# Row scores of a causal attention as four column tiles of 32 queries, with maxima taken block by block

**Profiler page.** How to read it: one execution, slowest core, us unless ns; L and a number is a source line. 1 busy time by engine, 2 the same in 40 slices (tenths; PEclk the granted TensorE clock), 3 DMA queues, 4 the chain that set the end, 5 groups by cost and what they waited for, 6 DMA issues and landing times.

```text
span 332.7 us, 5087 instructions
## 1 busy us (share of the span) xinstructions
PE 322.1 (97%) x1909; PEld 154.2 (46%) x1909; DVE 223.9 (67%) x376; ACT 162.9 (49%) x284; POOL 102.0 (31%) x137
## 2 busy tenths in 40 slices
PE   7999999998999999899999999999999999999995
PEld 2545444444554455454445445544554454434441
DVE  4679974996455765886787677767876875752114
ACT  1536278767533333664456445544655464453420
POOL 4110003848444444332223222311332232222220
PEclk9999999999999999999999999999999999999999
DMA  7951000263100000010111011101101110000003
GB/s 252 385 213 34 32 32 33 84 186 110 34 0 3 0 0 4 0 48 6 49 50 40 13 49 51 32 20 49 49 21 33 49 44 8 34 4 32 34 33 126
DMA packets 16825, 18.94 MB, mean 57 GB/s; under 512 B 3969, under 2 KB 13185, under 8 KB 16801
## 3 DMA queue, kind: packets, MB, share of 16 engines
q1 hardware_dynamic: 15984, 18.06, 16.7%
q10 hardware_dynamic: 816, 0.56, 0.5%
HBM read 13.23 MB, written 5.37 MB: 56 GB/s over the span
## 4 chain that ended last, share of the span: by engine, by line
PE 79%; DVE 10%; issue 3%; ACT 2%; DMA 2%; SPq 2%; POOL 0%; POOLq 0%; DVEq 0%; ACTq 0%
PE ps L851 16%; PE ps L882 10%; PE ps L942 10%; PE ps L909 9%; PE ps L931 9%; PE ps L785 8%; PE ps L959 6%; DVE negm L685 5%; PE ps L905 4%; PE ps L791 2%; SPq L243 2%; DMA x_sb<-x 1%; DVE xnT L715 1%; PE ps L776 1%; PE ps L868 1%
## 5 line engine op out<-in xcount | busy, mean ns | idle before, releaser
L685 DVE TENSOR_REDUCE negm<-ps 128x4 f32<-128x1024 f32 (+2 forms) x96 | 98.9, 1041 | 23.8 <-PE ps L909 23.8
L851 PE MATMUL ps<-xhl,mgu 128*128 128x512 f16 (+1 forms) x352 | 78.9, 379 | 0.0
L503 ACT ACTIVATE mgu<-ps 128x512 f32<-128x512 f32 x80 | 47.3, 597 | 43.5 <-PE ps L931 42.1
L503 ACT ACTIVATE early<-ps 128x512 f32<-128x512 f32 x80 | 47.3, 597 | 42.6 <-PE ps L931 41.2
L931 PE MATMUL ps<-raw,kstack 98*128 98x512 bf16 x160 | 59.9, 381 | 0.1
L909 PE MATMUL ps<-kstack,raw 96*128 96x256 bf16 (+3 forms) x256 | 56.2, 299 | 0.0
L882 PE MATMUL ps<-mdT,hbuf 128*128 128x512 f16 (+1 forms) x176 | 52.5, 379 | 0.0
L851 PEld LDWEIGHTS ps<-xhl,mgu 128*128 128x128 f16 (+1 forms) x352 | 34.5, 99 | 38.5 <-issue 0.6
L905 PE MATMUL ps<-maskq,identb 128*128 128x128 bf16 (+2 forms) x176 | 42.9, 244 | 1.6 <-DVE negm L685 1.3
L344 POOL TENSOR_SCALAR_AFFINE_SELECT mgu<-mgu 128x512 f32<-128x512 f32 x32 | 20.3, 635 | 65.8 <-ACT mgu L503 65.6
L344 POOL TENSOR_SCALAR_AFFINE_SELECT early<-early 128x512 f32<-128x512 f32 x32 | 20.3, 634 | 64.9 <-ACT early L503 64.7
(11 more groups left out here) (92 smaller groups left out, 305.7 us busy)
## 6 DMA issues: line engine op xcount, KB each, us to landing
raw<-q_parts SPq DMA_DIRECT2D x96, 64.0 KB, 2.3
q_parts<-hbuf SPq DMA_DIRECT2D x8, 256.0 KB, 2.3
out<-x_sb SPq DMA_DIRECT2D x8, 256.0 KB, 2.0
early<-wqT SPq DMA_DIRECT2D x1, 1024.0 KB, 7.7
x_sb<-x SPq DMA_DIRECT2D x2, 512.0 KB, 12.2
wo_sb<-woT SPq DMA_DIRECT2D x1, 1024.0 KB, 16.0
q_parts<-hbuf SPq DMA_DIRECT2D x8, 128.0 KB, 1.7
raw<-wg SPq DMA_DIRECT2D x1, 680.0 KB, 9.3
```

Of the source, the lines that this page charges most:

```text
L503: nc.scalar.activation(dst, ps[:, 4 + s % 2, :].rearrange("p (h q) -> p h q", h=GH), ACT.Exp, scale=float(HD) ** -0.5).then_inc(exp_ready, 1)
L685: nc.vector.tensor_reduce(negm[:, g % 2, heads[0]:heads[-1] + 1, t], src, axis=AX.X, op=ALU.max, negate=True).then_inc(rows_used, 1)
L851: last = nc.tensor.matmul(ps[0:rows, bank, :], w[:, c, m * P:m * P + rows], xh[:, c, t], start=c == 0 and h == 0, stop=c == DC - 1 and h == 1)
```

**Old kernel.**

| quantity | value |
|---|---|
| median of 3 runs | 334.38 us (334.33 to 334.42) |
| profiled execution | 334.44 us, span 332.7 us |
| TensorE matmul (PE) busy | 322.1 us, 97% of the span, 1909 instructions |
| TensorE weight load (PEld) | 154.2 us, 46%, overlaps PE |
| VectorE (DVE) busy | 223.9 us, 67%, 376 instructions |
| ScalarE (ACT) busy | 162.9 us, 49% |
| row-score matmuls, L909 | x256, 56.2 us busy |
| mask matmuls, L905 | x176, 42.9 us busy |
| maxima, L685 on VectorE | x96, 98.9 us busy |
| TensorE waiting for maxima at L905, 120 to 320 us | 1.3 us |
| window 210 to 230 us | PE busy 19.73 us, DVE 15.37 us, granted clock 1.00 |

**Computes.**

```python
q = (xn @ wq_w.T + wq_b).reshape(b, t, 32, 16)
k = (xn @ wk_w.T + wk_b).reshape(b, t, 1, 16)
v = (xn @ wv_w.T + wv_b).reshape(b, t, 1, 16)
scores = einsum('bqhd,bkd->bhqk', q, k[:, :, 0]) / sqrt(16)
scores = where(tril(ones((t, t))), scores, -inf)
attn = einsum('bhqk,bkd->bqhd', softmax(scores), v[:, :, 0])
x = x + attn.reshape(b, t, 512) @ wo_w.T + wo_b + ffn(xn)
# ffn(xn) = down(silu(gate(xn)) * up(xn)), hidden size 1360, ternary weights
```

**Patch.** A unit is now a list of blocks of 32 queries. For one block the four heads are four matmuls whose weights are 32 columns wide; they write to partitions 0 to 31, 32 to 63 and so on of the same bank columns, with keys up to the block's own end. The causal mask is added by one matmul per block, of 32 columns, with the weights `pick`, which repeat an identity of 32 four times. A block has a reduction of its own. The maxima then lie as 16 columns (one per block) with head and query on partitions, and the store and load through DRAM are reordered to that. The diff, cut to its core:

```diff
--- before.py
+++ after.py
@@ -42,7 +42,10 @@
 PW = GH * sum(WIDTH)
 DIAG = [s for s, (kc, t) in enumerate(BLOCKS) if kc == t]
 
-UNITS = [(1, (0, 1, 2, 3), 2), (0, (0, 1, 2, 3), 4), (2, (0, 1), 1), (2, (2, 3), 1), (3, (0, 1), 1), (3, (2, 3), 1)]
+QB = 32
+NQ = T // QB
+UNITS = [((0, 0, 0), (1, 0, QB), (2, 0, 3 * QB), (3, 0, 6 * QB), (4, 0, 10 * QB), (5, 1, 0), (6, 1, 6 * QB)), ((7, 0, 0),),
+         ((8, 0, 0), (9, 1, 0)), ((10, 0, 0), (11, 1, 0)), ((12, 0, 0), (13, 1, 0)), ((14, 0, 0), (15, 1, 0))]
 NU = len(UNITS)
 UNIT_AT = {0: 0, 2: 1, 3: 2, 5: 3, 7: 4, 9: 5}
 
@@ -156,15 +159,16 @@
         identf = sb("identf", [P, P])
         ident16 = sb("ident16", [P, P], FP16)
         identb = sb("identb", [P, P], BF16)
-        maskq = sb("maskq", [P, P], BF16)
-        negm = sb("negm", [P, 2, GH, TT])
-        mparts = sb("mparts", [P, 2, 2, GH * TT], BF16)
-        mrows = sb("mrows", [2 * GH * TT, 2, P], BF16)
+        pick = sb("pick", [QB, GH, QB], BF16)
+        maskq = sb("maskq", [QB, QB], BF16)
+        negm = sb("negm", [P, 2, NQ])
+        mparts = sb("mparts", [P, 2, 2, NQ], BF16)
+        mrows = sb("mrows", [2 * NQ, 2, P], BF16)
         rden = sb("rden", [P, 2, NB])
         ps = ctx.enter_context(nc.psum_tensor("ps", [P, 8, 512], FP32))
         q_dram = nc.dram_tensor("q_parts", [3, D, TOK], BF16, kind="Internal").ap()
 
-        m_dram = nc.dram_tensor("minus_maxima", [NG, 2 * GH * TT, P], BF16, kind="Internal").ap()
+        m_dram = nc.dram_tensor("minus_maxima", [NG, GH, 2, T], BF16, kind="Internal").ap()
 
 
         x_ld = [sem(f"x_ld{i}") for i in range(max(LOADED) + 1)]
@@ -247,10 +251,11 @@
 
             def load_maxima(g):
                 sp.wait_ge(mt_read, g + 1)
-                sp.dma_start(m_dram[g], mrows[:, g % 2, :]).then_inc(mrow_st[g % 2], 16)
+                sp.dma_start(m_dram[g].rearrange("h r (s q) -> (r s) h q", q=QB),
+                             mrows[:, g % 2, :].rearrange("s (h q) -> s h q", h=GH)).then_inc(mrow_st[g % 2], 16)
                 sp.wait_ge(mrow_st[g % 2], 16 * (g // 2 + 1))
-                sp.dma_start(qstack[BANDS:ROWS, (g % SLOTS) * GW:(g % SLOTS + 1) * GW],
-                             m_dram[g].rearrange("(r s) q -> r (s q)", r=2)).then_inc(mrow_ld[g % 2], 16)
+                sp.dma_start(qstack[BANDS:ROWS, (g % SLOTS) * GW:(g % SLOTS + 1) * GW].rearrange("r (h x) -> r h x", h=GH),
+                             m_dram[g].rearrange("h r x -> r h x")).then_inc(mrow_ld[g % 2], 16)
 
             out_t = out.rearrange("(n p) d -> p n d", p=P)
 
@@ -289,19 +294,22 @@
 
         @block.gpsimd
         def _(pool):
-            for m in (identf, ident16, identb, maskq):
+            for m in (identf, ident16, identb, pick, maskq):
                 nc.gpsimd.memset(m[:], 0.0).then_inc(filled, 1)
             nc.gpsimd.memset(ones[:], 1.0).then_inc(filled, 1)
             nc.gpsimd.memset(half[:], -0.5).then_inc(filled, 1)
             nc.gpsimd.memset(v_sb[:, :, HD:VW], 1.0).then_inc(filled, 1)
-            pool.wait_ge(filled, 7)
+            pool.wait_ge(filled, 8)
             nc.gpsimd.memset(kstack[BANDS:ROWS, :], 1.0).then_inc(filled, 1)
-            pool.wait_ge(filled, 8)
+            pool.wait_ge(filled, 9)
             for m in (identf, ident16, identb):
                 nc.gpsimd.affine_select(out=m[:], in_=m[:], compare_op=ALU.not_equal, fill=1.0, base=0,
                                         pattern=[[-1, P]], channel_multiplier=1).then_inc(consts, 1)
+            nc.gpsimd.affine_select(out=pick[:], in_=pick[:], compare_op=ALU.not_equal, fill=1.0, base=0,
+                                    pattern=[[0, GH], [-1, QB]], channel_multiplier=1).then_inc(consts, 1)
             nc.gpsimd.affine_select(out=maskq[:], in_=maskq[:], compare_op=ALU.is_ge, fill=MASKED, base=0,
-                                    pattern=[[-1, P]], channel_multiplier=1).then_inc(consts, 1)
+                                    pattern=[[-1, QB]], channel_multiplier=1).then_inc(consts, 1)
+
             def rsqrt(t):
                 pool.wait_ge(vare_ready, t.stop)
                 nc.gpsimd.tensor_tensor(rstd[:, t], vare[:, t], half[:, t], ALU.pow).then_inc(rstd_ready, t.stop - t.start)
@@ -673,23 +681,17 @@
                 nc.vector.tensor_tensor(x_sb[:, t, :], ps[:, bank, :], x_sb[:, t, :], ALU.add).then_inc(y_ready, 1)
 
             def maxima(g, n):
-                t, heads, per = UNITS[n]
-                keys = (t + 1) * P
-                bank = 4 * (g < EARLY) + 2 * (n % 2)
-                banks = slice(bank, bank + len(heads) // per)
                 dve.wait_ge(rows_ready, NU * g + n + 1)
-                if t < 2:
-                    src = ps[:, banks, 0:per * keys].rearrange("p b (h k) -> p (b h) k", h=per)
-                else:
-                    src = ps[:, banks, 0:keys]
-                nc.vector.tensor_reduce(negm[:, g % 2, heads[0]:heads[-1] + 1, t], src, axis=AX.X, op=ALU.max,
-                                        negate=True).then_inc(rows_used, 1)
+                for a, at, col in UNITS[n]:
+                    bank, keys = 4 * (g < EARLY) + 2 * (n % 2) + at, QB * (a + 1)
+                    last = nc.vector.tensor_reduce(negm[:, g % 2, a:a + 1], ps[:, bank, col:col + keys], axis=AX.X, op=ALU.max, negate=True)
+                last.then_inc(rows_used, 1)
 
             def split_maxima(g):
                 dve.wait_ge(rows_used, NU * (g + 1))
                 if g >= 2:
                     dve.wait_ge(mt_ready, g - 1)
-                flat = negm[:, g % 2].rearrange("p h t -> p (h t)")
+                flat = negm[:, g % 2]
                 nc.vector.tensor_copy(mparts[:, g % 2, 0, :], flat).then_inc(m1_ready, 1)
                 dve.wait_ge(m1_ready, g + 1)
                 nc.vector.tensor_tensor(mparts[:, g % 2, 1, :], flat, mparts[:, g % 2, 0, :],
@@ -699,7 +701,7 @@
                 dve.wait_ge(mt_ready, g + 1)
                 if g >= 2:
                     dve.wait_ge(mrow_st[g % 2], 16 * (g // 2))
-                nc.vector.tensor_copy(mrows[:, g % 2, :], ps[0:2 * GH * TT, 4 * (g + 1 < EARLY) + 3, 0:P // 2].bitcast(BF16)).then_inc(mt_read, 1)
+                nc.vector.tensor_copy(mrows[:, g % 2, :], ps[0:2 * NQ, 4 * (g + 1 < EARLY) + 3, 0:P // 2].bitcast(BF16)).then_inc(mt_read, 1)
 
             def turn_sums(g):
                 dve.wait_ge(pv_ready, g + 1)
@@ -766,7 +768,7 @@
             pe.wait_ge(zeros_ready, 1)
             for _ in range(WARM_UPS):
                 nc.tensor.matmul(ps[:, 7, :], zeros[:, 0:P], zeros, start=True, stop=True)
-            pe.wait_ge(consts, 4)
+            pe.wait_ge(consts, 5)
 
             def transposes(n):
                 pe.wait_ge(xn_ready, n + 1)
@@ -897,25 +899,22 @@
                     pe.wait_ge(rows_used, NU * g + n - 1)
                 if g >= 1 and n == 3:
                     pe.wait_ge(mt_read, g)
-                t, heads, per = UNITS[n]
-                keys = (t + 1) * P
-                for at in range(len(heads) // per):
-                    bank = 4 * (g < EARLY) + 2 * (n % 2) + at
-                    diag = ps[:, bank, 0:per * keys].rearrange("p (h k) -> p h k", h=per)[:, :, keys - P:keys]
-                    nc.tensor.matmul(diag, identb[:], maskq[:].unsqueeze(1).to_broadcast([P, per, P]),
-                                     start=True, stop=False, skip_group_check=True)
-                    for a in range(per):
-                        at_q = (g % SLOTS) * GW + heads[at * per + a] * T + t * P
-                        last = nc.tensor.matmul(ps[:, bank, a * keys:(a + 1) * keys], qstack[0:BANDS, at_q:at_q + P],
+                for a, at, col in UNITS[n]:
+                    bank, keys = 4 * (g < EARLY) + 2 * (n % 2) + at, QB * (a + 1)
+                    nc.tensor.matmul(ps[:, bank, col + keys - QB:col + keys], pick[:].rearrange("p h q -> p (h q)"), maskq[:],
+                                     start=col == 0, stop=False, skip_group_check=True)
+                    for h in range(GH):
+                        at_q = (g % SLOTS) * GW + h * T + a * QB
+                        last = nc.tensor.matmul(ps[h * QB:(h + 1) * QB, bank, col:col + keys], qstack[0:BANDS, at_q:at_q + QB],
                                                 kstack[0:BANDS, (g // GB) * T:(g // GB) * T + keys],
-                                                start=False, stop=a == per - 1, skip_group_check=True)
+                                                start=False, stop=True, skip_group_check=True)
                 last.then_inc(rows_ready, 1)
 
             def turn_maxima(g):
                 pe.wait_ge(mparts_ready, g + 1)
                 if g == NG - 1:
                     pe.wait_ge(rows_used, NU * NG)
-                nc.tensor.transpose(ps[0:2 * GH * TT, 4 * (g + 1 < EARLY) + 3, 0:P // 2].bitcast(BF16),
+                nc.tensor.transpose(ps[0:2 * NQ, 4 * (g + 1 < EARLY) + 3, 0:P // 2].bitcast(BF16),
```

(2 more changed lines are left out.)

**After the run.** Change in run time: +13.2%.

The changed kernel takes 381.62 us, the median of four runs (377.68 to 384.04), against 334.40 us before. The ratio is 1.132, with a 95% interval of 1.128 to 1.136: slower. It was predicted at 371 us, range 350 to 386. The ratio leaves out the two executions at a mean granted clock of 0.964 and 0.963 (384.04 and 383.86 us), so it stands for about 378.5 us and not for the median.

What follows compares the result with a forecast made beforehand. TensorE was taken to bound the kernel: 2.0 us of columns plus 3.1 and 0.6 us of shape changes, given as 5.1 to 5.7 us a group instead of 3.0, add 34 to 43 us: 371 us, range 350 to 386.

Steps and rivals of the forecast that it cites:

- What bounds the kernel: Where the change acts, 210 to 230 us: TensorE sets the time, busy 19.73 us of 20, VectorE 15.37.
- The columns saved: Row scores per group: 5,120 key and 2,048 mask columns become 4,352 and 512, about 2.0 us instead of 3.0.
- The strongest rival of the prediction: Shape changes between such small matmuls are hidden, only saved columns count: 319 us; chance of faster 0.08.
- The cost of a change: TensorE's tile shape, mask to tiles and back: 0.10 us to leave, 0.09 us to enter.
- The count: Shape changes per group: thirty-two at masks, 3.1 us, and six where a unit follows full-size matmuls, 0.6 us.
- the 5.1 us of the lower end: TensorE's time per group of four heads: 5.1 to 5.7 us instead of 3.0.
- the 34 to 43 us forecast: TensorE's added time over sixteen groups: 34 to 43 us, all on the bounding engine.
- VectorE's term: Sixteen reductions of 4,352 elements take 7.1 us instead of 6.3, at 0.16 us an instruction, hidden in the pass.

**Why the prediction was right, and what of it was mis-sized.**

**The main cause.** The kernel took 381.62 us against 334.40 because TensorE, which bounds it, changes its tile shape at every mask: from the mask matmul (weights of 32 rows by 128 columns) to the key tiles (96 by 32), back, and to and from the full matmuls around a unit. That is 36 changes per group of four heads, 34 more than before on balance, and each leaves the array without a stream for about 0.1 us. Some 8 us of the median are not this but a lower TensorE clock (below). Three other kernels and a control show the main cause. With the same instructions in another order, all masks of a unit ahead of its tiles (20 changes fewer per group), the kernel took 346.86 us. With the mask added by tiles that keep the columns' width (26 fewer, though 48 matmuls more per group), it took 339.19 us. And the kernel before, with nothing but its mask matmul cut from 128 rows to 32 (22 changes more per group), took 369.60 us, while a cut to 96 rows left it at 333.98 us.

The row scores of a group are worked in six units; the changed kernel's first one holds the seven shortest blocks of 32 queries (its place is taken by a unit of 256 keys in the kernels of the form before), and a 384-key unit ends with 384 keys in all of them.

| kernel | shape changes: seven-block or 256-key unit, 384-key unit | those units, us | mean of three passes between 229 and 281 us | time, us |
|---|---|---|---|---|
| before | 0, 0 | 0.88, 0.67 | 11.28 | 334.40 |
| changed | 15, 5 | 2.32, 1.09 | 13.73 | 381.62 |
| changed, masks first | 3, 3 | 1.10, 0.88 | 11.85 | 346.86 |
| changed, mask by tiles | 2, 2 | 1.02, 0.79 | 11.50 | 339.19 |
| before, mask of 32 rows | 4, 4 | 1.29, 1.07 | 13.36 | 369.60 |

A unit is counted from the start of the last full matmul ahead of it to the start of the next behind it, a pass of the main loop (one group) from one start of the weighted sums to the next; all were read at a clock of 1.00.

**What bounds the kernel: right.** TensorE was said to set the time, with VectorE's longer work hidden. In the changed kernel VectorE sat idle 67.6 us waiting for the row scores, and TensorE waited for the maxima only 0.3 us.

**The columns saved: right in size, but spent again even in the best variant.** The sum took 7,168 columns per group down to 4,864, 2.0 us instead of 3.0, and so 15 us off the kernel. Tiles do run side by side: with the mask by tiles, four matmuls of 352 keys, 0.59 us of columns if they were streamed one after the other, are followed by the next mask after 0.15 us (234.42 to 234.57 us in that run). But even that kernel, with no change of shape inside a unit, was 1.4% slower than before. Counted from where the full matmul ahead is streamed to the start of the next, its six units, with the transpose of the maxima and the weighted sums, add up to about 5.75 us a pass, as those of before do. Each of the six still enters the narrow shape and four leave it again, against two entries saved at the transpose and the sums: eight changes a group more than before are 0.8 us, and the 56 small matmuls of the seven-block unit take 0.14 us more than its columns and its two changes. Together that is nearly the whole saving of 0.96 us. On top of that TensorE waited 4.9 us for VectorE's maxima, in place of 2.1 us before. The strongest rival of the prediction, 319 us with all changes hidden, did not happen: from 155 to 320 us, wherever TensorE did not wait and the clock was 1.00, every change between bfloat16 matmuls left a gap, of 0.09 to 0.11 us but for a few up to 0.14.

**The cost of a change: right.** The prediction read 0.10 us to leave the narrow shape (weights 32 columns wide) at the transpose of the maxima (0.16 us from start to start, less 0.05 us of columns, is nearer 0.11) and 0.09 us to enter it at the weighted sums, the two tiled places of the kernel before. The changed kernel's starts give 0.10 to 0.11 us; 13 changes taken out of one unit give 1.30 us, 0.100 each; 22 put into the kernel before give 0.092 each over the whole kernel.
**The count: four too high.** Added were 38 changes per group. The unit ahead of the transpose and the one ahead of the weighted sums leave no shape, since those matmuls are also 32 columns wide: 36 remain, and the two entries that the transpose and the sums had before are gone too, so 34 are added. Nor do the terms give the range that was put on them: 3.7 us of changes and 2.0 us of columns are 5.7 us, the upper end, and the 5.1 us of the lower end has no term behind it. The 371 us forecast lies between the two, so that it came near the time at the full clock is partly luck; 34 changes at 0.1 us less 0.96 us of columns are 2.44 us a group, 39 us. Measured, the passes grew by 13.73 - 11.28 = 2.45 us; fourteen of them are 34.3 us. The two groups worked ahead of the passes add 5.2 us, estimated from the units' rows at 2.6 us each. Together that is 39.5 us, inside the 34 to 43 us forecast.

**The clock: left out.** The prediction priced everything at the full clock and had no term for a fall. In the changed kernel it fell to 1.2 GHz from about 146 to 170 us in the profiled execution, right behind a unit with 15 changes of shape and one with three, and the four executions had mean clocks of 0.963 to 0.986. 384.04 us at 0.964 and 377.68 at 0.986 put the full clock at an estimated 373.6 us, which is before plus 39 us. So of the 47 us of the median about 39 are changes of shape net of the saved columns, and the other 8 are the lower clock (4 to 10 us in the single executions). The median lies within the stated range because that was wide enough, not because this was foreseen. The Trainium skill, page TensorE: Matmul & The Clock Gate, Part 1, describes a gate that passes half of the pulses or all of them by how busy the array has been; the trace agrees on the levels, 0.50 and 1.00. That changes of shape bring the clock down is plausible, since the kernels with fewer of them had 0.988 to 1.00, but it is not shown. The kernel with all masks of a unit first and the one before with a mask of 32 rows had low stretches in the same part of the kernel (0.57 in the stretch from 144 to 148 us, 0.65 and 0.50 in those from 144 to 152 us). In both TensorE had also stood idle about then, busy 2.46 us from 140 to 144 us in the first and 3.33 us from 144 to 148 us in the second. The kernel with the mask by tiles was idle as long (busy 2.52 us from 140 to 144 us) and kept 1.00. What decides the clock here stays open.

**VectorE's term: too large, and harmless.** Sixteen reductions in place of six were to cost 7.1 us instead of 6.3 per group, hidden behind TensorE. Their busy time was 97.5 us over the kernel against 98.9 before, 6.1 against 6.2 a group: the fixed part of a short reduction, one right behind another, is by this estimate about 0.10 us and not 0.16 (97.5 us / 16, less 4,352 elements at 1.04 ns, over 16).

**What to carry to other kernels.**

Before splitting a matmul into column tiles, list the weight shapes (rows by columns) in the order in which TensorE meets them, and price every place where the shape differs from the one before at what a trace shows, here 0.1 us, the stream of 240 columns. A helper matmul between tiles (a mask, a bias) should have the tiles' own shape, or all of them should stand together ahead of the tiles. A high PE share says nothing of this (97% before and 98% after, with a third fewer columns in the row scores): compare starts with columns.

**What the runs showed of the hardware.**

The order of matmuls alone took a kernel from 381.62 to 346.86 us, of which an estimated 8 us are the changed kernel's lower clock: 35 identical instructions took 2.32 us interleaved and 1.10 us sorted by shape.
